# A transformer layer on eight cores: where the bias of the output projection is added

**Trace summary.** The page is one execution under the profiler, slowest core; times in us unless marked ns, Lnnn a source line. Parts: engine busy times, 40 slices in busy tenths (PEclk is TensorE's granted clock), DMA queues, the critical chain, the costliest instruction groups (busy, mean ns, idle before and its releaser), DMA issues.

```text
span 896.0 us, 13475 instructions; the slowest of 8 cores (886.7 to 896.0 us)
## 1 busy us (share of the span) xinstructions
PE 758.8 (85%) x4852; PEld 424.2 (47%) x4852; DVE 673.3 (75%) x977; ACT 408.4 (46%) x660; POOL 81.6 (9%) x129
## 2 busy tenths in 40 slices
PE   0288868378787978868788999999999999999998
PEld 0033323123333322223474868476584865848645
DVE  1466868758898885989889799969598695985840
ACT  1488967346865576656442526043150421504200
POOL 3121110001000101011000001010000100001010
PEclk9999989566575689889899999999999999999999
DMA  8999998999439696887792024232131321213041
GB/s 197 234 239 263 187 235 189 208 202 230 122 120 221 203 298 212 263 242 261 195 302 99 24 48 72 47 61 58 24 72 25 65 54 24 51 22 49 1 88 54
DMA packets 60448, 124.60 MB, mean 139 GB/s; under 512 B 22488, under 2 KB 29024, under 8 KB 56288
## 3 DMA queue, kind: packets, MB, share of 16 engines
q0 software_dynamic: 22384, 54.80, 30.9%
q1 hardware_dynamic: 38000, 68.94, 25.1%
HBM read 112.45 MB, written 25.17 MB: 154 GB/s over the span
## 4 chain that ended last, share of the span: by engine, by line
PE 59%; DVE 15%; DMA 13%; issue 5%; ACT 5%; SPq 2%; POOL 1%; DVEq 0%; ACTq 0%; POOLq 0%
PE psX L874 11%; PE psY L874 11%; PE psOT L855 11%; PE psV L855 6%; PE psS L855 6%; DMA xs<-xoth 4%; DMA WA<-wv_in 3%; PE psY L686 3%; PE psOT L751 2%; SPq L430 2%; DMA wst<-wfc_in 2%; DMA gat<-gat 2%; DMA wpq_scr<-uq 2%; DVE nmf L1066 2%; DVE wfcT L1033 2%
## 5 line engine op out<-in xcount | busy, mean ns | idle before, releaser
L874 PE MATMUL psX<-wpT,hq 128*128 128x512 bf16 x448 | 134.1, 381 | 3.2 <-DVE hq L1184 3.2
L874 PE MATMUL psY<-wpT,hq 128*128 128x512 bf16 x448 | 133.8, 380 | 0.0
L1157 DVE TENSOR_REDUCE hpart<-h 128x256 f32<-128x1024 f32 x56 | 107.9, 1927 | 11.1 <-ACT h L1424 10.6
L1424 ACT ACTIVATE h<-psV,bfc 128x256 f32<-128x256 f32 x64 | 30.3, 473 | 187.8 <-PE psV L855 187.7
L855 PE MATMUL psOT<-xqT,wfcT 128*128 128x256 bf16 x896 | 107.0, 273 | 0.0
L855 PEld LDWEIGHTS psOT<-xqT,wfcT 128*128 128x128 bf16 x896 | 87.7, 98 | 10.1
L686 PE MATMUL psY<-lnT,WA 128*128 128x512 bf16 x256 | 63.4, 400 | 18.8 <-ACT lnT L1297 14.8
L1183 DVE TENSOR_TENSOR hq<-h,hM 128x1024 bf16<-128x1024 f32 x64 | 78.0, 1218 | 1.8 <-DVE hM L1165 1.8
L855 PE MATMUL psV<-xqT,wfcT 128*128 128x256 bf16 x512 | 67.2, 275 | 6.3 <-DMA xqT<-xq1a 5.9
L1424 ACT ACTIVATE h<-psOT,bfc 128x256 f32<-128x256 f32 x112 | 52.8, 472 | 38.6 <-PE psOT L855 38.6
L874 PEld LDWEIGHTS psX<-wpT,hq 128*128 128x128 bf16 x448 | 43.9, 98 | 55.2 <-issue 4.4
(11 more groups left out here) (166 smaller groups left out, 1263.6 us busy)
## 6 DMA issues: line engine op xcount, KB each, us to landing
wst<-wfc_in SPq DMA_DIRECT2D x16, 1024.0 KB, 8.2
wst<-wpj_in SPq DMA_DIRECT2D x16, 1024.0 KB, 9.8
xs<-xoth POOLq DMA_DIRECT2D x24, 512.0 KB, 11.9
xr<-xown POOLq DMA_DIRECT2D x16, 512.0 KB, 9.1
wpq_scr<-uq SPq DMA_DIRECT2D x16, 512.0 KB, 8.2
xt<-y SPq DMA_DIRECT2D x16, 512.0 KB, 4.0
wpT<-wpq_scr SPq DMA_DIRECT2D x16, 512.0 KB, 8.0
y<-ob POOLq DMA_DIRECT2D x28, 256.0 KB, 4.8
```

The source lines that it names most:

```text
L874: return E.matmul(ps.rearrange("p (c n) -> p c n", n=64), hq[(8 * g + e // 4) % 12][:, e % 4, 128 * u:128 * u + 128], wpT[:, 8 * hf:8 * hf ...
L1157: E.tensor_reduce(out=dst, in_=h[:, 4 * c:4 * c + 4, :].rearrange("p e t -> p t e"), axis=AXX, op=ALU.max, apply_absolute_value=True)._wai ...
L1424: E.activation(out=h[:, e, :], in_=fbank[b][:, 0:256], func=ACT.Gelu, bias=bfc[:, e:e + 1])._wait_ge(s_fc1, NE * of + e + 1).then_inc(s_ge ...
```

**Old kernel.**

| what | value |
|---|---|
| median of 3 runs | 897.68 us (896.88 to 901.49) |
| profiled execution, its own time | 897.59 us |
| its span in the profile (slowest core) | 896.0 us |
| PE busy | 758.8 us (85%) |
| DVE (VectorE) busy | 673.3 us (75%) |
| ACT (ScalarE) busy | 408.4 us (46%) |
| POOL (GpSimd) busy | 81.6 us (9%) |
| chain that ended last, by engine | PE 59%, DVE 15%, DMA 13%, issue 5%, ACT 5%, SPq 2%, POOL 1% |

**Task.**

```python
def layer(x):                                  # x: (2, 8192, 1024), float32
    n = layernorm(x)
    q = n @ Wq + bq                            # 16 heads of 64
    summary = chunk_means(n, 64)               # 128 chunks
    k, v = summary @ Wk + bk, summary @ Wv + bv
    out = softmax(q k^T / 8, causal by chunk) v
    x = x + (out @ Wo + bo)                    # bo: the bias of this study
    h = gelu(block_quant(layernorm(x)) @ block_quant(w_fc).T + b_fc)      # 4096 wide
    return x + block_quant(h) @ block_quant(w_proj).T + b_proj
```

**Modification.** The single-row matmuls are gone from the projection. The row `bo` is loaded into all 128 partitions in place of one (same address, cast to bfloat16 by the transfer as before), and GpSimd adds it to each residual tile in its buffer, behind the load of that tile and ahead of VectorE's addition, which now waits for that add. The add of tile t+1 stands in GpSimd's queue behind the store of tile t. The broadcast of `b_proj` over the same memory waits for the last of these adds.

```diff
+    bob = at("bob", [128, D], BF16, R3 + 75008)
...
-                        E.dma_start(out=brow, in_=bo_in)._wait_ge(s_value, NSLOT).then_inc(s_brow, 16)
+                        E.dma_start(out=bob, in_=bo_in.broadcast_to([128, D]))._wait_ge(s_value, NSLOT).then_inc(s_brow, 16)
...
                 for t in range(16):
+                    if t == 0:
+                        E.wait_ge(s_brow, 32)
+                    E.tensor_tensor(out=xa_buf[t % 4], in0=xa_buf[t % 4], in1=bob, op=ALU.add
+                                    )._wait_ge(s_xa[t % 4], 16 * (t // 4 + 1)).then_inc(s_xb, 1)
                     yield
                     yield
                     E.dma_start(out=y_out[128 * t:128 * t + 128, :], in_=xa_buf[t % 4])._wait_ge(s_xsum, t + 1).then_inc(s_xm[t % 4], 16)
...
-            E.dma_start(out=bpb, in_=bpj_in.broadcast_to([128, D]))._wait_ge(s_proj, 16).then_inc(s_brow, 16)
+            E.dma_start(out=bpb, in_=bpj_in.broadcast_to([128, D]))._wait_ge(s_xb, 16).then_inc(s_brow, 16)
...
                         for m in range(8):
-                            E.matmul(ps, oT_at(s, m, 128 * u, 128), WB[:, m, 512 * hf:512 * hf + 512],
-                                     start=(m == 0), stop=False)
-                        if t == 0 and hf == 0:
-                            E.wait_ge(s_brow, 32)
-                        ins = E.matmul(ps, orow, brow[:, 512 * hf:512 * hf + 512], start=False, stop=True)
+                            ins = E.matmul(ps, oT_at(s, m, 128 * u, 128), WB[:, m, 512 * hf:512 * hf + 512],
+                                           start=(m == 0), stop=(m == 7))
...
                     E.scalar_tensor_tensor(out=xa_buf[k], in0=(psOT, psX)[t % 2], scalar=1.0, in1=xa_buf[k],
-                                           op0=ALU.mult, op1=ALU.add, accum_out=xsum[:, t:t + 1])._wait_ge(s_xa[k], 16 * (t // 4 + 1)).then_inc(s_xsum, 1)
+                                           op0=ALU.mult, op1=ALU.add, accum_out=xsum[:, t:t + 1])._wait_ge(s_xb, t + 1).then_inc(s_xsum, 1)
```

More of the change, by code:

```diff
@@ L388, in build_nc @@
         s_score, s_exp, s_mix, s_rden, s_oT = sem("score"), sem("exp"), sem("mix"), sem("rden"), sem("oT")
-        s_proj, s_xsum, s_nm2, s_sq = sem("proj"), sem("xsum"), sem("nm2"), sem("sq")
+        s_xb, s_proj, s_xsum, s_nm2, s_sq = sem("xb"), sem("proj"), sem("xsum"), sem("nm2"), sem("sq")
         s_r2, s_ab2, s_x2n, s_x2q = sem("r2"), sem("ab2"), sem("x2n"), sem("x2q")
```

**Estimate beforehand.** Between 310 and 440 us the chain was taken to run mostly through the weights' rounding, the transfers it hands on and their issue. The sum was 897.7 - 1 + 2 + 4 = 902.7 us, range 894 to 915.

**After the run.** Change in run time: +3.1%.

The changed kernel takes 926.29 us (median of 4 runs, 923.83 to 928.18) against 898.42 us before, run beside it: a ratio of 1.0306, 95% interval 1.0285 to 1.0327, some 27.5 us slower. The profiled execution has a span of 922.2 us on its slowest core, core 3.

The account below looks back on a forecast made before the run.

Parts of the forecast that it names:

- the removed 13.0 us of TensorE's time would give about 1 us: Projection, 310 to 440 us: 6.6 + 6.4 us of TensorE's time goes, little of it on the path; a gain of 1 us.
- an add takes 1.2 to 2.4 us: Each of 16 GpSimd adds: one to two times VectorE's 1.22 us for as many elements, 19.5 to 39 us for all.
- VectorE would lose a tenth to a fifth of the adds' time, 4 us: VectorE's rounding, on the chain, may be slowed by a second engine on the same memory; estimated cost 4 us.
- a rival with one chance in four: Each GpSimd add shuts VectorE out for its whole length; half of 39 us on the chain, about 916 us; one in four.
- waits in GpSimd's queue cost about 2 us: Tile 13's add ends after VectorE took that tile before, a wait of 0.4 to 1.6 us; 2 us for all such places.

**Why the prediction was wrong.**

The main cause of the loss is the length of the 16 adds on GpSimd: each, 2.13 us when nothing holds it, holds up VectorE's steps that read two operands from SBUF. With the adds cut to 32 of 1024 columns, and everything else as changed, the kernel was 0.70% slower than before in place of 3.06%; so their length is worth 2.36%, about 21 of the 27.5 us. VectorE's busy time went from 673.3 to 695.8 us with the adds and back to 673.0 us with the short ones.

- That the removed 13.0 us of TensorE's time would give about 1 us: right. With the matmuls left out and nothing added the kernel was 1.9 us faster (0.21%, interval 0.06 to 0.36). The stretch waits for the rounding of the weights and the transfers behind it.
- That an add takes 1.2 to 2.4 us: right, 2.13 us undisturbed.
- That VectorE would lose a tenth to a fifth of the adds' time, 4 us: this step failed. It lost 22.5 us of busy time to 37.1 us of adds, six tenths. The fraction stood on no row. In the kernel before, on core 3, the steps with two operands in SBUF add up to 61.6 of the 113.8 us from the first tile's addition to the last, so that an add placed anywhere there would meet one about half the time (an estimate). Such a step took 4.46 us in place of 2.29 beside an add of 2.14 us, while a step with an operand in PSUM kept its 0.68 us. The place of the adds in GpSimd's queue is not the reason: with each add moved ahead of the store before it VectorE was still busy for 19.2 us longer. Nor are waits on the adds needed: twelve full adds whose result nobody used made VectorE's busy time 15.1 us longer and the unchanged kernel 0.89% slower.
- The prediction had this as a rival with one chance in four: each add shuts VectorE out for its whole length, half of 39 us reaches the end, 916 us. The mechanism was that one, though only for steps with two operands in SBUF. The Trainium skill, "SBUF — State Buffer", section "Who interferes with whom", says it for this very kind: "A DVE instruction with two SBUF inputs contends with a GpSimd instruction that reads SBUF". The trace agrees, 4.46 us against 2.29, and also where the page says that a VectorE instruction with at most one SBUF input, outside what it calls 2-port perf modes, is free of it (0.68 us in both kernels). The rule deserved the forecast rather than a quarter of the chances.
- That the broadcast load costs nothing: the prediction did not price it at all, though its chain of waits had the single-row load with 2.4% of 310 to 445 us. The broadcast alone made the kernel 0.61% slower, 5.5 us. Four tile loads wait behind it in the same queue and landed after 9.4 to 17.6 us, not 5.2 to 9.5, on core 3, and the first add can't start before its tile has landed. VectorE's queue stood there for 11.06 us at the first tile. With these 5.5 us the 916 us of the rival would have been near 922.
- That waits in GpSimd's queue cost about 2 us: not settled. With each add moved ahead of the store before it the kernel was 2.68% slower, not separated from 3.06%. Behind the first tile VectorE waited 4.5 us for adds on core 3.

The parts come near the whole. The broadcast load alone cost 5.5 us. The changed kernel with the single-row load cost 15.6 us, and its adds, of a tile with itself, were 0.23 us shorter each, 3.7 us in all (an estimate). That makes some 25 of the 27.5 us, and the rest is within the intervals. One thing stays open: twelve unused adds cost 8 us for 15.1 us of VectorE's busy time, the change about 21 us for 22.5. Part of it is idle time that was still there to absorb the former (VectorE idled 7.4 us less); how the rest divides between held steps and waits for a late add was not isolated.

**What to carry to other kernels.**

Work moved to an engine with idle time is not free when it holds up steps of the busy engine. Here those were VectorE's steps with both operands in SBUF: ask what share of the stretch they fill before giving such work a price (about half here, and six tenths of the adds' time were lost). A matmul of a single row that costs 13 us of a busy engine in all can still be the cheapest place for a bias, where that engine is not what the stretch waits for. A broadcast load ahead of loads in the same queue made those loads land later; look at their time to landing.

**What the runs showed of the hardware.**

A stall cost twice on TensorE here. In the changed kernel it stood for 16.31 us behind VectorE at the first tile. The stretches of core 3 around it (us, busy of PE, PEld, DVE, ACT, POOL, granted clock, DMA share, GB/s):

```profile
318.00:332.00 14.00, 0.00 (x0) 0.00 (x0) 5.34 (x9) 0.00 (x0) 4.83 (x3) 0.61 0.60 212
332.00:338.00 6.00, 5.90 (x18) 1.62 (x18) 3.37 (x3) 5.07 (x6) 0.00 (x0) 0.50 0.48 157
```

After the idle time the granted clock is 0.50, the lower of its two levels (1.2 GHz). Eight projection matmuls took 3.54 us then, in the chain of waits of 332 to 338 us,

```profile
333.75 3.54 PE psX L827 x8
```

and 1.90 us ahead of the stall, in the timeline of TensorE:

```profile
313.55 1.90 PE L827 MATMUL psX<-WB,qT 128*128 128x512 bf16 x8
```

The second tile's addition then waited for these matmuls (2.63 us on VectorE), where TensorE's time had been to spare. This comes with the late first tile and not with the adds' length: with adds of 32 columns the same wait of 2.6 us is there.
